# Moving TensorE's operands within SBUF: a loaded tile 192 bytes modulo 512 in front of the streamed one in all seven stages

**Profiler page.** The page is one execution under the profiler, slowest core; times in us unless marked ns, Lnnn a source line. Parts: engine busy times, 40 slices in busy tenths (PEclk is TensorE's granted clock), DMA queues, the critical chain, the costliest instruction groups (busy, mean ns, idle before and its releaser), DMA issues.

```text
span 357.8 us, 7106 instructions
## 1 busy us (share of the span) xinstructions
PE 352.6 (99%) x2446; PEld 329.6 (92%) x2446; DVE 317.0 (89%) x673; ACT 270.2 (76%) x608; POOL 210.3 (59%) x174
## 2 busy tenths in 40 slices
PE   8899999999999999999999999999999999999996
PEld 7798999999899999989999999999999999999996
DVE  4798989899888989999898998989899898687855
ACT  5789779596977959687795968779596877958650
POOL 5055828395582838558284865828476482747542
PEclk9999999999999999999999999999999999999999
DMA  8505656584763757475566847557673644746003
GB/s 262 192 18 136 176 137 170 163 194 127 173 194 106 183 178 191 120 180 166 146 172 176 185 125 160 166 158 178 179 165 87 152 141 127 174 129 135 0 2 117
DMA packets 130291, 53.15 MB, mean 149 GB/s; under 512 B 108618, under 2 KB 126544, under 8 KB 130256
## 3 DMA queue, kind: packets, MB, share of 16 engines
q1 hardware_dynamic: 129552, 52.18, 55.6%
q10 hardware_dynamic: 544, 0.52, 0.4%
q0 software_dynamic: 160, 0.01, 0.0%
HBM read 27.14 MB, written 25.56 MB: 147 GB/s over the span
## 4 chain that ended last, share of the span: by engine, by line
PE 96%; DVE 3%; issue 0%; DVEq 0%; POOL 0%; POOLq 0%
PE psum L285 30%; PE psum L287 30%; PE psum L286 30%; PE psum L335 2%; PE psum L388 2%; PE psum L300 1%; DVE mixk L650 0%; DVE stats L623 0%; DVE mixr L654 0%; DVE t_lo L663 0%; DVE x_lo L643 0%; PE psum L412 0%; PE psum L355 0%; PE psum L328 0%; DVE raw_w L688 0%
## 5 line engine op out<-in xcount | busy, mean ns | idle before, releaser
L847 POOL TENSOR_TENSOR x_all<-x_all,gate 128x512 f32<-128x512 f32 x30 | 38.9, 1320 | 92.9 <-DVE x_all L741 92.9
L574 ACT ACTIVATE probs<-psum,neg_max 128x512 f32<-128x512 f32 (+1 forms) x64 | 33.4, 525 | 35.3 <-DVE neg_max L723 35.3
L829 POOL TENSOR_TENSOR mixk_lo<-mixk,mixk_hi 128x1024 fp32r<-128x1024 f32 x16 | 38.6, 2411 | 20.7 <-ACT mixk_hi L526 20.7
L285 PE MATMUL psum<-v_hi,pT_hi 128*128 128x256 f32 x160 | 46.2, 289 | 0.0
L286 PE MATMUL psum<-v_lo,pT_hi 128*128 128x256 f32 x160 | 44.9, 281 | 0.0
L287 PE MATMUL psum<-v_hi,pT_lo 128*128 128x256 f32 x160 | 44.9, 280 | 0.0
L862 POOL TENSOR_TENSOR act_lo<-act,act_hi 128x512 fp32r<-128x512 f32 x31 | 39.6, 1301 | 0.0
L829 POOL TENSOR_TENSOR mixr_lo<-mixr,mixr_hi 128x1024 fp32r<-128x1024 f32 x16 | 38.4, 2398 | 1.0 <-ACT mixr_hi L526 1.0
L858 POOL TENSOR_TENSOR act<-relu 128x512 f32<-128x512 f32 x32 | 32.7, 1044 | 5.8 <-ACT relu L581 5.8
L285 PE MATMUL psum<-w_hi_r,mixr_hi 128*128 128x256 f32 x128 | 36.0, 281 | 0.0
L285 PE MATMUL psum<-w_hi_v,x_hi 128*128 128x256 f32 x128 | 36.0, 281 | 0.0
(11 more groups left out here) (117 smaller groups left out, 1268.1 us busy)
## 6 DMA issues: line engine op xcount, KB each, us to landing
prob_rows<-probs SPq DMA_DIRECT2D x15, 640.0 KB, 2.9
raw_w<-prob_rows SPq DMA_DIRECT2D x60, 160.0 KB, 4.3
x_all<-in_L_attn_x SPq DMA_DIRECT2D x15, 512.0 KB, 4.4
out<-x_all SPq DMA_DIRECT2D x15, 512.0 KB, 3.9
xn_rows<-xn SPq DMA_DIRECT2D x14, 512.0 KB, 2.6
raw_qk<-xn_rows SPq DMA_DIRECT2D x56, 128.0 KB, 3.3
x_all<-in_L_attn_x SPq DMA_DIRECT2D x2, 256.0 KB, 3.8
out<-x_all SPq DMA_DIRECT2D x4, 128.0 KB, 1.8
```

What stands on the lines that cost most here:

```text
L285: nc.tensor.matmul(dst, s_hi, m_hi, start=(n == 0), stop=False)
L574: nc.scalar.activation(probs[:, PROB_AT[i]:PROB_AT[i] + (i + 1) * P], score_tile(i, (i + 1) * P), ACT.Exp, bias=neg_max[:, i:i + 1], accum ...
L829: nc.gpsimd.tensor_tensor(lo[:, :, :], whole[:, :, :], f32(hi[:, :, :]), ALU.subtract).then_inc(lo_ready, 1)
L847: nc.gpsimd.tensor_tensor(x_all[:, b % SLOTS, two, :], x_all[:, b % SLOTS, two, :], gate[b % 2][:, two, :], ALU.add).then_inc(y_ready, 1)
```

**Old kernel.**

- measured time, median of 3: 359.93 us
- the profiled execution's own time, and its span: 359.59 us, 357.8 us
- TensorE matmuls busy: 352.6 us (99%), 2446 matmuls
- weight loads busy: 329.6 us (92%)
- VectorE, ScalarE, GpSimd busy: 317.0, 270.2, 210.3 us
- granted TensorE clock: 0.999 of full speed

**Task.**

```python
xn = layernorm(x)                                   # per token
k, q, v = (xn @ W.T + b for W, b in ((Wk, bk), (Wq, bq), (Wv, bv)))
attn = softmax(where(causal, q @ k.T / 16, -inf)) @ v
x_prev = xn shifted by one token, zero in front
xr, xk = mu_r * xn + (1 - mu_r) * x_prev, mu_k * xn + (1 - mu_k) * x_prev
ffn = sigmoid(xr @ W_r.T) * (relu(xk @ W_k.T) ** 2 @ W_v.T)
out = x + attn + ffn
```

**Change tried.** Only the sizes of the unused tiles change, and one of them moves from behind `t` to in front of it. No instruction is added, removed or moved; the tiles behind each filler lie elsewhere.

```diff
-        sb("filler_a", [P, 8])
+        sb("filler_a", [P, 40])
         x_hi, x_lo = sb("x_hi", [P, NC, S], F32R), sb("x_lo", [P, NC, S], F32R)
...
+        sb("filler_t", [P, 48])
         t_hi, t_lo = sb("t_hi", [P, NC, S], F32R), sb("t_lo", [P, NC, S], F32R)
-        sb("filler_b", [P, 16])
         v_hi = [sb(f"v_hi{n}", [P, NT, D], F32R) for n in range(2)]
         v_lo = [sb(f"v_lo{n}", [P, NT, D], F32R) for n in range(2)]
-        sb("filler_c", [P, 16])
+        sb("filler_c", [P, 80])
         probs = sb("probs", [P, PROB_COLS])
...
-        sb("filler_d", [P, 8])
+        sb("filler_d", [P, 56])
         w_hi, w_lo = {}, {}
         for names in (("m", "kf"), ("v", "r", "vf")):
...
             if "m" in names:
-                sb("filler_e", [P, 16])
+                sb("filler_e", [P, 96])
```

**Forecast.** TensorE, busy 99% of the span, was taken as the bound. Short matmuls were to gain 5.5 us and long ones 0 to 2.3 us, less 1 us for VectorE's waits: 354.0 us, range 350.5 to 359.0.

**Effect.** The edit hardly moved the run time (+0.5%).

The changed kernel takes 361.49 us (361.06 to 362.04, 6 runs) against 359.83 us (359.42 to 360.39, 6 runs) of the kernel before on the same chip: ratio 1.005, 95% interval 1.004 to 1.006. It is 1.7 us slower. The profiled execution took 361.56 us, span 359.7 us.

What follows compares the result with a forecast made beforehand.

Steps and rivals of the forecast that it cites:

- TensorE sets the time, and that only the step from one matmul to the next can change: Whole kernel: TensorE busy 99% of the span; the change acts only on the time between matmul starts, adding no instruction.
- the quick pace of one stage is the effect of its place: Gates, values, attention, six short scores: at 192 bytes they go to 113.8 ns like the channel mix, gaining 5.5 us.
- the long matmuls gain 0 to 4 ns each at 192: The 36 matmuls of 384 and 512 columns a sequence: moved to 192 bytes, they gain another 0 to 2.3 us.
- The way to the other side: Keys and t projection lose 10 ns a matmul at 192, 3.8 us, short ones gain nothing: 363.7 us; slower had chance 0.10.
- VectorE's ring with ScalarE: VectorE waits 13.3 us for ScalarE's x_hi, which a faster TensorE doesn't shorten; 1 us taken off the gain.

**Why the prediction was wrong.**

The forecast was a gain of about 6 us, to 354.0 us, with a range of 350.5 to 359.0; measured were 361.49 us, 1.7 us more than before. The main cause of the miss is that the pace of a stage of short matmuls (256 columns) doesn't follow from its place, the distance between its loaded and its streamed tile, alone. The values and the attention, which hold 54 of the 84 short matmuls of a sequence and were to bring 3.5 us, kept 117.8 ns at 192 bytes modulo 512. The channel mix, whose two tiles kept their 192, went from 113.4 to 117.8 ns a matmul, 0.106 us a sequence and 1.7 us over 16, because the stage ahead of it, the values, had been moved from 320 to 192. A second loss is as large: the long matmuls (512 columns), for which no row had stood at 192, were slower there, 1.6 us. The gates' gain of 1.4 us and 0.3 us from the scores against these two losses make the kernel 1.6 us slower by the stages, 1.7 measured.

- **That TensorE sets the time, and that only the step from one matmul to the next can change: right.** TensorE's busy time rose by 1.9 us, with the same instructions and no new wait. The stages' differences add up to 98 ns a sequence, 1.6 us over 16.

- **That the quick pace of one stage is the effect of its place: this step failed.** The forecast took the channel mix (113.8 ns, at 192) against the gates and the attention (117.9 ns, at 320 and 448) and gave 113.8 ns to all 84 short matmuls of a sequence, 5.5 us. Of these only the gates took it, 89 ns a sequence, 1.4 us; the values and the attention kept 117.8 ns at 192, the short scores gained 12 ns a sequence, 0.2 us, and the stage that the rule was read from lost it. The rule came from one stage at 192 in one sequence, and nothing in the rows set its place apart from the stage it follows. Two runs show what stood behind it. In the changed kernel with the values alone back at 320 the channel mix took 2.727 us a sequence instead of 2.827, and the kernel 359.79 us, level with 359.81 of the kernel before beside it; in the kernel before with the values alone moved to 192 it took 2.830 instead of 2.721, and the kernel 361.31 us. The values themselves took 2.83 us in all four, but for the second sequence with its pause. Restoring the channel mix's own distance to the byte left it at 2.827.

- **What the place does and what the entry does.** The short matmuls have two lasting paces. Which of them a stage falls into depends on its place and on how it is entered; neither alone tells it. With only the long stages put back to 256 the gates, at 192 and unmoved against their weights, went from 113.4 back to 117.8 ns, and the attention, unmoved too, came down to 113.4. With only the values moved in the kernel before, the gates, still at 320, ran at 113.3 in the last sequence. So even the gates' gain in the changed kernel isn't shown to come from their place alone. With TensorE brought to a standstill ahead of every stage the values and the attention at 192 ran at 113 ns, while the channel mix at 192 stayed at 118. In the first sequence, where TensorE pauses ahead of the channel mix, that stage ran at 113.3 from its sixth matmul on in all seven layouts without added waits, wherever the values lay. The trace of before held the warning: in the last sequence, where the channel mix follows the gates, it ran 12 matmuls at about 117 ns and went on at about 114 behind a short wait, with its tiles where they always are.

- **That the long matmuls gain 0 to 4 ns each at 192: wrong in sign.** The forecast had no row for a long one at 192 and estimated 0 to 2.3 us of gain all the same. They lost: keys 227.5 to 233.3 ns and t projection 229.8 to 232.3, together 0.101 us a sequence, 1.6 us. In the kernel before with these two stages alone moved to 192 they lost 0.118 us a sequence, the other stages gave 0.010 back, and 16 times the difference is 1.7 us; that kernel took 361.85 us against 360.21 of the kernel before beside it. Put back to 256 alone in the changed kernel, they won 0.132 us a sequence.

- **The way to the other side named both halves** (long matmuls that like 256, a channel mix that was quick for another reason than its place) at 363.7 us; all ways to a slower kernel together were given a chance of 0.10. The long ones lost less than the 10 ns a matmul assumed there, and the gates did gain.

- **That VectorE's ring with ScalarE takes 1 us of the gain:** not put to a test, since there was no gain; its waits were 13.3 us in both traces.

The Trainium skill, in "TensorE: Matmul & The Clock Gate", section "Step-by-step: what each phase is for", says that TensorE has two independent read ports of SBUF and that loading the next weights takes no read bandwidth from the running matmul. The runs here neither bear that out nor refute it, but addresses count all the same: the same instructions ran at 113.4 or 117.8 ns, and at 226.6 or about 233, when only unused tiles changed their sizes. Whether the load and the stream got in each other's way, no run shows. Its section "Back-to-back issue gap" gives, for what it calls the isolated gap of a single matmul, columns / 2.4 + 2.5 ns, by estimate 109 and 216 ns for 256 and 512 columns. By the traces, with full clock granted, even the quick pace is 113.4 and 226.6; the measurement decides.

What stays open: what holds a pace; what a stage takes over from the stages ahead, since the values left the channel mix quick or slow at the same time of their own, and the long stages reached the attention past two stages that kept theirs; and why an added standstill leads the values, gates and attention to the quick pace and the channel mix not. The starts in the records don't tell it. One difference of the channel mix, that by the kernel its results go to other banks of PSUM, where the matmuls write, than those of the values and gates, wasn't tried. That other engines' accesses to the moved tiles play a part wasn't tried by itself either; but a stage's times repeat within a few ns over nearly all of 14 sequences, and the two runs that turned the channel mix moved nothing but the weights, which no other engine touches in the middle of the kernel. They moved the weights of the gates and the channel mix too, by the same multiples of 512 bytes in both; since the channel mix turned one way in the one and the other way in the other, that shift isn't the cause.

**What to carry to other kernels.**

Where nothing but addresses changes, read the pace of every stage from start to start, in all sequences and above all in the odd ones (first, last): one stage that runs at two paces with its tiles in place shows that the place isn't the whole rule. Layout changes to back-to-back matmuls weren't additive stage by stage here; a stage that shows no difference itself can cost the next one 4% (2.72 against 2.83 us). Move one pair of tiles at a time and time the whole turn: here the seven layouts with the same instructions lay between 359.2 and 361.9 us, and the quickest of them was not the one in which all stages stand alike.

**What the runs showed of the hardware that had not been expected.**

- Matmuls of 256 columns with a fresh 128-column weight load each settle at 113.4 or at 117.8 ns from start to start, those of 512 at 226.6 or above it, in turns of 231 and 236 or evenly at 233 to 234, at a granted clock of 1.000 or 0.999 in all runs. A pace of the short ones, once settled, lasted to the end of the stage unless TensorE had to wait; the same stage at the same addresses could settle at either.
- Long matmuls with their two tiles 256 bytes apart modulo 512 left the slow pace: the keys of the kernel before start with 232 and 231 ns and are at 227 from the third on, its t projection from the eighth on. At 192, behind the first two, they stayed at about 230 to 236.
- The pace of a stage can depend on where the tiles of the stage ahead lie, though that stage takes the same time in either place (values 2.83 us, channel mix behind them 2.72 or 2.83).
- A standstill ahead of a stage cost about 0.3 us (31.9 us more than the changed kernel for 7 in each of 16 sequences), far more than the 0.1 us that a pace is worth.
